# Handing gathers to the stage whose target lies 4, 7, 10 or 13 pieces behind the release of their buffer, in place of 15

## The chip, the cores and the metric

The kernel runs on one core of a Trainium2 chip. The metric is the time of one execution on the device, in microseconds (us); lower is better. TensorE (PE) multiplies, VectorE (DVE) and ScalarE (ACT) work element by element, GpSimd (POOL) here issues indirect DMAs, and SyncE (SP) issues the plain DMAs.

## What is computed

The reference is a two-layer network on an image batch of 2 x 64 x 64 pixels with 256 channels. Layer 0 is a deformable attention: each pixel takes, for each of 8 groups of channels, 9 samples at positions that the pixel itself determines, and each sample is bilinear, from 4 corners. Layer 1 is an attention over the 4096 tokens of an image, and then a routed feed-forward layer with 8 experts.

```python
x = x + _L0_conv_ref(_gn(x), ...)             # qkv, depthwise conv, offsets, then per group g:
#   k_list.append(_flow_warp(k_map[:, sl], off) * mask[:, None])   9 samples, 4 corners each
#   attn = softmax(qh . k); out = attn . v; out @ proj_w + proj_b
t = _to_tokens(x)
t = t + _L1_attn_ref(_ln_t(t), ...)           # three-tap convs to q, k, v; 8 heads, 4096 keys
t = t + _L1_ffn_ref(_ln_t(t), ...)            # gate, sort by expert, two matmuls, back
```

## The kernel before

**Tiles, groups and buffers.** Layer 0's sampling works on 64 tiles of 128 pixels (two images of 32 tiles). A tile has 8 groups, and each group has one buffer in SBUF, `slot[g]`, that holds the 9 samples of this group for one tile. A group is filled by `gather` (L652 to L663): 9 indirect DMAs, which POOL issues one after the other on line L661. Below, "9.6" means group 6 of tile 9. The gather of 9.6 may start when VectorE has read 8.6 out of the same buffer for the last time, in `values` (L759), which raises the semaphore `values_made`; POOL waits for it.

**Pieces.** VectorE's share of a tile is cut into 30 numbered pieces (`PIECES = 2 * HALF`, `HALF = 15`), two half tiles of four groups each. In a half tile, pieces 0 to 7 multiply the gathered keys with q (L707, which waits for the gather) and sum them (L713), 8 to 10 make the softmax, and 11 to 14 are the four `values` (L759), one for each group. So group j of a half tile is released at piece 11 + j of that half, and its next contents are first read 19 + j pieces after that.

**Stages.** The sampling is not a stage of its own. It runs inside other stages, as a passenger: the maps and the tables of image 1, the projections to q, k and v, and the attention of layer 1. Their order is M (maps of image 1), P00, A00, T (tables of image 1), P01, A01, P02, A02, P03, A03, P10, A10, P11, A11, P12, A12, P13, A13: P is a projection (`stage_project`), A an attention (`stage_attention`), the digits are the image and the quarter of its tokens. After them come the stages of mixing, routing and experts. In M, T, P and A the programs of PE, ACT, DVE and SP interleave their own work with so many pieces of the sampling. Every stage has a target, the number of pieces that are to be done when it ends:

| M | P00 | A00 | T | P01 | A01 | P02 | A02 | P03 | A03 | P10 | A10 | P11 | A11 | P12 | A12 |
|---|---|---|---|---|---|---|---|---|---|---|---|---|---|---|---|
| 282 | 315 | 370 | 522 | 555 | 715 | 795 | 1060 | 1093 | 1462 | 1495 | 1550 | 1583 | 1743 | 1776 | 1932 |

A projection of P02's kind first catches up: its tokens must have been sampled before they are projected, so that it begins with 47 pieces (715 to 762) and then runs the usual 33 beside its own work.

**POOL.** In each of these stages POOL has nothing to do but gathers, and its whole program for the stage is a list of groups, made when the kernel is built: `sa.pool(pool, upto)`, with the target of the stage. A group goes to the first stage whose target is at least 15 pieces behind the release of its buffer:

```python
todo = [j for j in range(self.done["POOL"], B * TILES * G) if self.freed(j) + HALF <= target]
```

Here `freed(j)` is the piece that releases the buffer, counted from the start, so that 8.6, piece 30 x 8 + 15 + 11 + 2 = 268, gives 283 for 9.6. Within the stage POOL takes its list in order, each group as soon as the group before is issued and its buffer is free.

**The end of a stage.** `Stage.__exit__` (L72 to L75) and the block's own exit put barriers of all engines between two stages: no engine starts the next stage before each of them has finished this one. Gathers that are in flight may land in the next stage.

Of the kernel before, what the change touches and what calls it, by code (L numbers as in the profile page):

```python
# [13 lines left out]
B, H, W, C = 2, 64, 64, 256  # L14
N = H * W
CH = C // P
TILES = N // P
G, K, HC = 8, 9, C // 8
# [23 lines left out]
HALF = 15  # L42
# [53 lines left out]
def prepare_weights(nc, stack, block, d, s, keep):  # L96
# [19 lines left out]
    @block.gpsimd  # L116
    def _(pool):
        pool.memset(offset_w.taps[:, :, :], 0.0).then_inc(zeroed, 1)
        pool.memset(zeros[:, :], 0.0).then_inc(blank, 1)

        pool.wait_ge(blank, 1)
        for i in range(FILLS):
            pool.dma_start(s["buf"].rearrange("(i p r) n -> i p (r n)", i=FILLS, p=P)[i], zeros[:, :]).then_inc(blanked, 16)
# [23 lines left out]
    def end(pool):  # L147
        pool.wait_ge(blanked, 16 * FILLS)
# [4 lines left out]
def stage_maps(nc, d, s, keep):  # L153

    with Stage(nc) as stack:
# [65 lines left out]
        @block.gpsimd  # L221
        def _(pool):
            for t in pad:
                pool.memset(t[:, :, :], 0.0).then_inc(pad_free, 1)
            for t in outq:
                pool.memset(t[:, :, :], 0.0).then_inc(edges, 1)
            for t in outkv:
                pool.memset(t[:, :], 0.0).then_inc(edges, 1)
            end_of_weights(pool)
# [329 lines left out]
class Sampling:  # L559
# [106 lines left out]

    def pool(self, pool, target):

        todo = [j for j in range(self.done["POOL"], B * TILES * G) if self.freed(j) + HALF <= target]
        for j in todo:  # L670
            self.gather(pool, j // G, j % G)
        self.done["POOL"] += len(todo)

    def freed(self, j):

        n, g = divmod(j, G)
        return self.PIECES * (n - 1) + HALF * (g // 4) + 11 + g % 4
# [2095 lines left out]
```

## Time and profile before

| | |
|---|---|
| time, median of 3 runs | 9894.29 us (9891.74 to 9895.19) |
| the profiled execution: time, span | 9903.69 us, 9901.9 us |
| PE, DVE, POOL, ACT busy | 75%, 54%, 52%, 38% of the span |
| gathers (L661) | 4608 DMAs, 4898.6 us of POOL |
| DMA | 1304.36 MB, 132 GB/s over the span |

The span is that of the instructions of one execution on the chip; the time is measured around it. Shares of busy time are averages over some twenty stages that have different limits, so that they don't tell what a change of the stages' seams does. "Idle before" is the time in which an engine had nothing to run ahead of an instruction, and "<-" names what ended that time.

### The profile page before, as it was taken

The page shows a single profiled execution, that of the slowest core. Times are in us where ns is not written, and L with a number is a line of the kernel's source. Part 1 is how long each engine was busy: PE and PEld are TensorE (multiplying, and loading weights), DVE is VectorE, ACT ScalarE, POOL GpSimd, SP SyncE. Part 2 cuts the span into 40 slices and gives each one's busy share as a digit, 9 for nine tenths or more (in the row PEclk, how much of TensorE's full clock was granted, in tenths as well). Part 3 has the DMA queues.
Part 4 walks back from the last instruction along what each step waited for, and adds up shares of the span by engine and source line. Part 5 has one row for each costly group of instructions (what it writes and reads, how often), then busy time and mean ns, then how long its engine had stood idle before and what let it go on. Part 6 is the DMA issues. An engine that isn't in the chain of part 4 may idle for free. (4 is left out here: it accounts for less than half of the span.)

```text
span 9901.9 us, 94070 instructions
## 1 busy us (share of the span) xinstructions
PE 7447.2 (75%) x30874; PEld 4048.0 (41%) x30874; DVE 5366.8 (54%) x10195; ACT 3744.3 (38%) x5459; POOL 5156.4 (52%) x4864
## 2 busy tenths in 40 slices
PE   7723233754795599968999976996999699989699
PEld 3612122453343244434444433443444244435466
DVE  6555554565565466656666655664653366644233
ACT  2100000410363166625666522661666155541222
POOL 1068786677676767766777765776730000001222
PEclk9866666876898699988999978997999799998899
DMA  3843334576553544445445355545431311116221
GB/s 127 295 153 111 113 108 154 169 267 216 162 152 100 183 130 139 141 154 148 133 146 153 116 175 160 157 132 172 139 94 37 102 33 50 43 29 167 82 70 55
DMA packets 652453, 1304.36 MB, mean 132 GB/s; under 512 B 176820, under 2 KB 385995, under 8 KB 637329
## 3 DMA queue, kind: packets, MB, share of 16 engines
q0 software_dynamic: 234240, 639.57, 21.2%
q1 hardware_dynamic: 399312, 583.50, 19.3%
q10 hardware_dynamic: 18432, 75.51, 1.9%
q8 instruction: 238, 3.90, 0.2%
q14 instruction: 231, 1.88, 0.1%
HBM read 1003.44 MB, written 299.88 MB: 132 GB/s over the span
## 5 line engine op out<-in xcount | busy, mean ns | idle before, releaser
L661 POOL DMA_INDIRECT sa_slot<-s_table,sa_rec x4608 | 4898.6, 1063 | 2371.8 <-issue 1418.1
L1669 DVE CUSTOM_DVE_ANT_0 a_above<-a_late,a_above 128x512 f32<-128x512 f32 x1600 | 1101.7, 689 | 1440.1 <-PE a_late L1521 1334.6
L1601 ACT ACTIVATE a_p<-a_s 128x1024 f32<-128x1024 f32 x1600 | 1628.9, 1020 | 121.1 <-PE a_s L1559 119.3
L1610 ACT ACTIVATE a_above<-a_diff 128x512 f32<-128x512 f32 x1600 | 956.7, 598 | 1758.9 <-PE a_diff L1509 1499.9
L1576 PE MATMUL a_ctx<-a_p,a_v 128*64 128x512 f32 x6400 | 1559.8, 608 | 82.2 <-issue 81.8
L816 PE MATMUL sa_sums<-keep_ident,sa_vals 128*128 128x128 f32 x4608 | 678.5, 297 | 776.1 <-DVE sa_vals L759 776.0
L1559 PE MATMUL a_s<-a_q,a_k 98*128 98x512 f32 x3200 | 1046.0, 410 | 0.0
L707 DVE TENSOR_TENSOR sa_slot<-sa_slot,sa_q 128x1152 f32<-128x1152 f32 x512 | 693.0, 1354 | 627.9 <-DMA sa_slot<-s_table,sa_rec 627.9
L816 PEld LDWEIGHTS sa_sums<-keep_ident,sa_vals 128*128 128x128 f32 x4608 | 608.1, 155 | 865.6 <-DVE sa_vals L759 792.3
L1509 PE MATMUL a_diff<-a_kd,a_q 96*128 96x512 f32 x1600 | 724.4, 453 | 303.6 <-DMA a_q<-s_q 263.4
L1521 PE MATMUL a_late<-a_k,a_q 96*128 96x512 f32 x1600 | 813.6, 509 | 147.0 <-DVE a_pair_max L1669 144.6
L2174 POOL MEMSET x_ctx<- 128x2 f32 x2 | 0.2, 104 | 1589.3 <-POOLq L75 1589.3
L1576 PEld LDWEIGHTS a_ctx<-a_p,a_v 128*64 128x64 f32 x6400 | 400.3, 137 | 819.3 <-issue 686.8
L1521 PEld LDWEIGHTS a_late<-a_k,a_q 96*128 96x128 f32 x1600 | 318.3, 199 | 1018.4 <-issue 626.1
L1995 DVE TENSOR_REDUCE a_chunk_max<-a_max 128x1 f32<-128x512 f32 x896 | 552.7, 680 | 309.2 <-PE a_max L1871 309.1
L713 DVE TENSOR_REDUCE sa_dots<-sa_slot 128x36 f32<-128x1152 f32 x512 | 690.7, 1349 | 6.7
L759 DVE TENSOR_TENSOR sa_vals<-sa_slot,sa_corner 128x1152 f32<-128x1152 f32 x512 | 681.0, 1354 | 1.7
L1559 PEld LDWEIGHTS a_s<-a_q,a_k 98*128 98x128 f32 x3200 | 583.3, 192 | 126.1 <-ACT a_p L1601 29.2
L1946 ACT ACTIVATE a_p<-a_s 128x1024 f32<-128x1024 f32 x448 | 454.8, 1024 | 452.6 <-PE a_s L1904 447.6
L1178 PE MATMUL p_c<-p_hT,p_w 128*128 128x512 f32 x1152 | 525.4, 615 | 14.8 <-DVE p_lo L1263 12.2
L1509 PEld LDWEIGHTS a_diff<-a_kd,a_q 96*128 96x128 f32 x1600 | 321.9, 201 | 417.6 <-DMA a_q<-s_q 265.2
L1871 PE MATMUL a_max<-a_k,a_q 96*128 96x512 f32 x896 | 378.8, 476 | 87.7 <-DMA a_q<-s_q 44.1
(283 smaller groups left out, 7883.1 us busy)
## 6 DMA issues: line engine op xcount, KB each, us to landing
sa_slot<-s_table,sa_rec POOLq DMA_INDIRECT x4608, 3.3
s_table<-t_rows ACTq DMA_DIRECT2D x64, 1024.0 KB, 7.5
a_q<-s_q SPq DMA_DIRECT2D x160, 384.0 KB, 4.3
s_part<-a_o SPq DMA_DIRECT2D x160, 256.0 KB, 2.3
t_qwin<-s_dwq SPq DMA_DIRECT2D x64, 512.0 KB, 7.1
t_kvwin<-s_dwkv SPq DMA_DIRECT2D x64, 386.0 KB, 12.0
a_kd<-s_kd SPq DMA_DIRECT2D x128, 192.0 KB, 4.9
a_o<-s_part SPq DMA_DIRECT2D x96, 256.0 KB, 2.8
```

The source lines that it names most:

```text
L661: pool.indirect_dma_start(out=self.slot[g][:, k, :, :, :].rearrange("p c a n -> p (c a n)"), out_offset=None, in_=self.s["table"][n // TIL ...
L707: t.inc(dve.tensor_tensor(k, k, q, ALU.mult))
L713: t.inc(dve.tensor_reduce(self.dots[g // 4][:, g % 4, :, :].rearrange("p k c -> p (k c)"), k, AX_X, ALU.add))
L759: dve.tensor_tensor(self.vals[:, :, j * HC:(j + 1) * HC], v, w.to_broadcast([P, 4 * K, HC]), ALU.mult)\
L816: mm = pe.matmul(self.ps_sum[i], self.vals[:, j, :], self.keep.ident[:, :], start=(j == 0), stop=(j == 4 * K - 1), is_transpose=True)
L1509: pe.matmul(self.ps_diff, self.q[run.n % self.QR][0:3 * HD, t * P:(t + 1) * P], self.kd_tile(run.head, g)[:, :], start=True, stop=True).th ...
L1521: pe.matmul(self.ps_late, self.q[run.n % self.QR][0:3 * HD, t * P:(t + 1) * P], self.k[run.head % self.KR][0:3 * HD, at:at + CHUNK], start ...
L1559: mm = pe.matmul(self.ps_s[slot % 2][:, i * CHUNK:(i + 1) * CHUNK], self.k[run.head % self.KR][:, kb * P:(kb + 1) * P], self.q[run.n % sel ...
L1576: mm = pe.matmul(self.ps_ctx[i * 2 * HD:(i + 1) * 2 * HD, :], self.v_and_ones(run.head, kb), self.p[slot % P_SLOTS][:, i * CHUNK:(i + 1) * ...
L1601: act.activation(self.p[slot % P_SLOTS][:, :], self.ps_s[slot % 2], ACT.Exp, scale=float(HD) ** -0.5).then_inc(self.exped, 1)
L1610: act.activation(self.above[slot % n][:, :], self.ps_diff, ACT.Relu).then_inc(self.diff_got, 1)
L1669: dve.tensor_tensor_reduce(above, self.ps_late, above, 1.0, LOWEST, ALU.add, ALU.max, self.pair_max[:, t, j:j + 1]).then_inc(self.late_got, 1)
```

## The change

One condition is replaced. A group now goes to the first stage whose target is at least 4, 7, 10 or 13 pieces behind the release of its buffer, for the first to the fourth group of a half tile; before, it was 15 for each.

```diff
-        todo = [j for j in range(self.done["POOL"], B * TILES * G) if self.freed(j) + HALF <= target]
+        todo = [j for j in range(self.done["POOL"], B * TILES * G) if self.issued(j) <= target]
         for j in todo:
             self.gather(pool, j // G, j % G)
         self.done["POOL"] += len(todo)
+
+    def issued(self, j):
+
+        return self.freed(j) + 4 + 3 * (j % 4)
```

No instruction is added or removed, and the order of the gathers is the same. Only the places change at which POOL's one long list is cut into stages. The first piece that reads a group lies 19 to 22 pieces behind its release, so that every group is still handed over in the stage that reads it, or in an earlier one.

## Rows read from the trace of the kernel before

**Rows 1.** Profile page, costliest groups: gathers; count, busy us, mean ns, idle before

```profile
L661 POOL DMA_INDIRECT sa_slot<-s_table,sa_rec x4608 | 4898.6, 1063 | 2371.8 <-issue 1418.1
```

**Rows 2.** Waits of DVE for gathers in M, T, P02: us, times, longest

```profile
DVE sa_slot L707 <- DMA sa_slot<-s_table,sa_rec: 410.5, 63, 9.2
...
DVE sa_slot L707 <- DMA sa_slot<-s_table,sa_rec: 117.4, 21, 10.1
...
DVE sa_slot L707 <- DMA sa_slot<-s_table,sa_rec: 90.7, 12, 9.2
```

**Rows 3.** Timeline around the end of M: start, us, engine, line, idle before

```profile
1549.23 1.36 DVE L759 TENSOR_TENSOR sa_vals<-sa_slot,sa_corner 128x1152 f32<-128x1152 f32 x1
...
1564.21 0.95 POOL L661 DMA_INDIRECT sa_slot<-s_table,sa_rec  x1 [0.30 <-issue]
...
1575.27 0.14 DVE L1230 MEMSET p_va<- 128x32 f32 x2 [24.69 <-PEq L75]
```

**Rows 4.** Timeline of POOL: first gather of twelve stages, idle before it; P00 first

```profile
1575.48 0.94 POOL L661 DMA_INDIRECT sa_slot<-s_table,sa_rec  x1 [10.33 <-POOLq L75]
...
1719.39 0.94 POOL L661 DMA_INDIRECT sa_slot<-s_table,sa_rec  x1 [25.99 <-POOLq L75]
...
1918.57 0.94 POOL L661 DMA_INDIRECT sa_slot<-s_table,sa_rec  x1 [34.49 <-POOLq L75]
...
2431.96 0.94 POOL L661 DMA_INDIRECT sa_slot<-s_table,sa_rec  x1 [10.33 <-POOLq L75]
...
3115.95 0.94 POOL L661 DMA_INDIRECT sa_slot<-s_table,sa_rec  x1 [31.29 <-POOLq L75]
...
3415.18 0.94 POOL L661 DMA_INDIRECT sa_slot<-s_table,sa_rec  x1 [16.42 <-POOLq L75]
...
4306.71 0.94 POOL L661 DMA_INDIRECT sa_slot<-s_table,sa_rec  x1 [21.88 <-POOLq L75]
...
5690.88 0.94 POOL L661 DMA_INDIRECT sa_slot<-s_table,sa_rec  x1 [7.77 <-POOLq L75]
...
5828.51 0.94 POOL L661 DMA_INDIRECT sa_slot<-s_table,sa_rec  x1 [46.51 <-POOLq L75]
...
6031.72 0.94 POOL L661 DMA_INDIRECT sa_slot<-s_table,sa_rec  x1 [8.96 <-POOLq L75]
...
6170.84 0.94 POOL L661 DMA_INDIRECT sa_slot<-s_table,sa_rec  x1 [46.77 <-POOLq L75]
...
6719.80 0.95 POOL L661 DMA_INDIRECT sa_slot<-s_table,sa_rec  x1 [7.46 <-POOLq L75]
```

**Rows 5.** Timeline of POOL: gather of 11.4 in A00

```profile
1781.66 0.94 POOL L661 DMA_INDIRECT sa_slot<-s_table,sa_rec  x1 [15.62 <-DVE sa_vals L759]
```

**Rows 6.** Timeline, releases and gathers of 13.0 in T, 51.0 in A10, 54.4 in A11

```profile
1953.55 3.90 DVE L759 TENSOR_TENSOR sa_vals<-sa_slot,sa_corner 128x1152 f32<-128x1152 f32 x3
...
1965.01 0.95 POOL L661 DMA_INDIRECT sa_slot<-s_table,sa_rec  x1 [0.30 <-issue]
...
5907.05 1.35 DVE L759 TENSOR_TENSOR sa_vals<-sa_slot,sa_corner 128x1152 f32<-128x1152 f32 x1
...
5926.27 0.95 POOL L661 DMA_INDIRECT sa_slot<-s_table,sa_rec  x1 [0.30 <-issue]
...
6301.84 1.35 DVE L759 TENSOR_TENSOR sa_vals<-sa_slot,sa_corner 128x1152 f32<-128x1152 f32 x1
...
6316.35 0.95 POOL L661 DMA_INDIRECT sa_slot<-s_table,sa_rec  x1 [0.30 <-issue]
```

**Rows 7.** Timeline of DVE: last four releases in A02, P00, P10 and P11

```profile
4268.05 5.17 DVE L759 TENSOR_TENSOR sa_vals<-sa_slot,sa_corner 128x1152 f32<-128x1152 f32 x4
...
1698.35 5.16 DVE L759 TENSOR_TENSOR sa_vals<-sa_slot,sa_corner 128x1152 f32<-128x1152 f32 x4
...
5781.18 5.16 DVE L759 TENSOR_TENSOR sa_vals<-sa_slot,sa_corner 128x1152 f32<-128x1152 f32 x4
...
6127.48 5.16 DVE L759 TENSOR_TENSOR sa_vals<-sa_slot,sa_corner 128x1152 f32<-128x1152 f32 x4
```

## The prediction

> **What bounds the kernel now.** The change moves POOL's gathers across the seams between stages, so three views matter: what a gather costs POOL, which stage waits for gathers at all, and who ends each stage.
>
> First the page's group of gathers. One gather takes 1.063 us on the mean and is followed by 0.31 us of issue (1418.1 us over 4608), so a group of nine costs POOL 9 x 1.371 = 12.3 us [rows 1]. Where VectorE is quiet it is 0.95 + 0.30, so 11.2 us for a group [rows 3].
>
> Then the waits. VectorE waits for gathers in three stages: 410.5 us in M, 117.4 in T and 90.7 in P02 [rows 2]. In the other stages a gather is there before it is read, and a stage that gets a group earlier can't become shorter by it.
>
> Last the seams. At the end of M VectorE is done at 1549.23 + 1.36 = 1550.6 us, POOL issues until 1565.2, and VectorE's first instruction of P00 comes at 1575.27, after 24.69 us of idle time that POOL's queue ended [rows 3]. The whole core waits for POOL there. POOL itself is idle for 10.33 us between its last gather of M and its first of P00 [rows 4]: that is what a seam costs after the last gather, even where nobody else is late. The rows of the first gather of each stage give this idle time for every seam. The five shortest are 7.46 to 10.33 us, mean 9.0 (ends of M, T, A03, A10, A11) [rows 4]: there POOL is last, or as late as the last. Elsewhere it is 16 to 47 us, and what exceeds 9.0 is room: POOL is through before the others.
>
> **The change, part by part.** Which groups move follows from the targets. M ends at 282. 9.6 and 9.7 have their buffers released at pieces 268 and 269, and at 15 behind, 283 and 284, they went to P00. Now they ask for 268 + 10 = 278 and 269 + 13 = 282, and go to M. The same sum at every seam gives the groups that pass it forward: M 2, P00 1, A00 3, T 2, P01 1, A01 3, P02 1, A02 3, P03 1, A03 2, P10 3, A10 2, P11 3, A11 1, P12 2; 30 in all. Each is nine DMAs that POOL issues before the barrier instead of after it; SP's queue is not touched. I price a group at 11.5 us, between 11.2 and 12.3 and nearer to the first, since most of them now stand where VectorE has done its sampling of the stage.
>
> Two things can happen at a seam. The stage before it gets longer by what doesn't fit into the room, where the group's release lies ahead of POOL's last gather: n x 11.5 + 9.0 less the idle time now. And the stage behind it begins with so many groups done, a head start that is worth something only while POOL paces that stage.
>
> Tails without a head start. POOL's list in P00 begins one group earlier, but in A00 POOL waits 15.62 us for VectorE's release of 11.4 [rows 5]; such waits for a release eat a head start whole, and A01, A02 and A03 have them too (four stages with one pattern).
> - M: POOL is last, 2 x 11.5 = +23.0.
> - A00: 34.5 + 9.0 - 34.49 = +9.0. A01: 34.5 + 9.0 - 31.29 = +12.2. A02: 34.5 + 9.0 - 21.88 = +21.6 [rows 4]. The releases are in time: in A02 the first of the four begins at 4268.05 [rows 7], and POOL's last gather ends at 4306.71 - 21.88 = 4284.8.
> - A03: POOL is as late as the last, +23.0.
> - P00: its group, 11.0, is released at 1698.35 + 1.35 = 1699.7 [rows 7], 19.7 us ahead of the first gather of A00. It needs 11.5 + 9.0 = 20.5, so +0.8, and P01 is its twin: together +1.6.
> - P11: three groups from 6127.48 + 1.35 = 6128.8 [rows 7] to 6163.3, 7.5 us ahead of 6170.84, so +1.5. P10: from 5782.5 to 5817.0, 11.5 us ahead of 5828.51, so nothing; P03 and P12 also find room. What hides these groups is the projection's last stores, which follow VectorE's last piece; without that cover P10 and P11 would cost 34.5 each.
>
> Stages with a head start. How much of it is kept is the smallest gap between a release and its gather, since POOL can't run further ahead than that.
> - T: 13.0 is released at 1953.55 + 1.35 = 1954.9 and issued at 1965.0 [rows 6], so 10.1 of 34.5 us are kept, and the tail is 23.0: +12.9.
> - A10: 51.0 is released at 5908.4 and issued at 5926.3 [rows 6]: 17.9 kept, tail 23.0, +5.1.
> - A11: 54.4, 6303.2 and 6316.35 [rows 6]: 13.2 kept, tail 11.5, -1.7.
> - P02: it begins with a catch-up in which VectorE waits for nearly every group (12 times, 90.7 us [rows 2]), so all three groups count: -34.5. Its own tail: 11.5 + 9.0 - 16.42 = +4.1 [rows 4]. Together -30.4.
>
> Sum: 23.0 + 9.0 + 12.2 + 21.6 + 23.0 + 1.6 + 1.5 + 12.9 + 5.1 - 1.7 - 30.4 = +77.8 us. Against the profiled execution, 9903.69, that is 9981.5; it is 9.4 us above the median of the runs, 9894.29, and the same difference gives 9972 there.
>
> The 9.0 us after the last gather carry much of this. The row of a gather ends at 1565.16 and the seam is over only 10.33 us later, with VectorE long done [rows 3, 4]. The Trainium skill says why a row's end is not the end of a gather: in Perfetto Trace Analysis, section DMA Instruction — SWDGE (GPSIMD), it reports that the profiled end of a DMA issued by GpSimd is that of descriptor generation, not of the movement of data. Who took the row's end for the end of the stage would leave 9.0 out at A00, A01, A02 and all of the small tails, and come to 9894 + 44 = 9938; the trace speaks for the seam's full cost.
>
> **Bounds.** There are 18 groups in the tails that cost. At 11.2 us the sum falls by 5, at 12.3 it rises by about 14. The cost of a seam, 7.46 to 10.33 instead of 9.0, enters in seven of the seams with room: some 9 us either way. So the forecast's own range is +60 to +100 us, 9955 to 9995.
>
> **Rivals.** *Stores of the projections are slowed (slower still).* P00 with ten groups took 1719.39 - 1575.48 = 143.9 us, P10 and P11 with eight 137.6 and 139.1 [rows 4]: 2.8 us for a group more. Groups that now come late in a projection run beside its last stores: 1 + 1 + 1 + 1 + 3 + 3 + 2 = 12, so up to +34 on top, 9894 + 78 + 34 = 10006. For it: projections end on their stores. Against it: their totals hardly change (10 to 9, 11 to 9, 8 to 9). This decides if a late group costs as much as an average one.
>
> *The next stage gives the tail back (no change).* The gathers are the same 4608, so a stage that starts late could end on time. Price: the tails come off, about 0, 9894. For it: P02 shows that it can be so. Against it: only three stages have VectorE waiting for gathers [rows 2], and two of these are entered from a seam that the head start crosses.
>
> *POOL's idle time is filled (faster).* POOL paces the sampling, and its seams hold idle time [rows 4]. If a stage could end without POOL, the tails would be free, and the head starts remain: -34.5 - 10.1 - 17.9 - 13.2 = -75.7, 9819. It decides at one place: whether a stage's end waits for POOL. At the end of M it does, for 24.69 us [rows 3]. The Trainium skill (Perfetto Trace Analysis, section What "DMA-bound" means) counts a DMA-issuing engine whose track is solid with DMA slices as a bound of its own, and by that rule work moved into POOL's idle time should be a gain; in the row of 13.0's gather POOL's track is solid, 0.30 us between slices [rows 6], but not at the seams.
>
> **How the numbers follow.** Forecast 0.73, stores 0.16, given back 0.05, filled 0.04, anything else 0.02. The predicted time is the forecast's, 9972. The range takes the forecast's own, reaches up to the stores' case, 10006, and goes 10 us below the forecast's lower end, for a seam that costs less than the cheapest shown: 9945 to 10006. Given back and filled are left out. A difference of 0.2%, 20 us, is about what a measurement of this kernel can tell from no change. Faster by more than that 0.05, within it 0.06, slower 0.89.
>
> **What would show it.** The idle time ahead of the first gather falls to 7 to 11 us at the seams behind M, P00, A00, T, P01, A01, P02, A02, A03, A10, P11 and A11, with the other engines idle until POOL is done. VectorE's waits for gathers in P02 fall from 90.7 to about 56 us, in 9 waits, and in T by about 10; in M they stay at 410. A00, A01, A02 and A03 are longer by 9 to 23 us, P02 shorter by 30. Wrong would be: attention stages of the old length (the end doesn't wait for POOL, or the tail after a gather is shorter), T shorter than before (a head start kept whole), or projections longer by over 5 us (stores).

## The result and the profile after

The changed kernel takes 9972.30 us (median of 8 runs, 9967.13 to 9987.42); the kernel before took 9893.13 us beside it (median of 8, 9877.33 to 9896.96). The ratio is 1.0084, 95% interval 1.0073 to 1.0095: 79 us slower, where +77.8 was forecast.

The profiled execution after has a span of 9983.6 us, 81.7 more. POOL does the same work: the page's group of gathers says 4893.8 us in 4608 gathers, against 4898.6 [rows 1]. What changed is where POOL stands idle. First its waits over the whole span (what it waited for: us, times, longest):

```profile
POOL sa_slot L661 <- issue: 1386.2, 4550, 0.3
POOL sa_slot L661 <- DMA sa_q<-s_qpix: 488.8, 1, 488.8
POOL sa_slot L661 <- DVE sa_vals L763: 424.7, 42, 33.9
POOL sa_slot L661 <- POOLq L75: 160.4, 15, 19.3
```

Before, the third line was 137.6 us in 23 waits and the fourth 323.5 in 14; the fifteenth seam, the one in front of A01, stands under "issue" there, with 26.1 us. So 189 us of idle time left the seams (323.5 + 26.1 - 160.4), and 287 us appeared as waits for the release of a buffer. POOL comes to a stage's groups earlier and then waits for VectorE there.

The timeline around the end of M (start, us, engine, line, idle before), which answers to [rows 3]:

```profile
1546.05 1.36 DVE L763 TENSOR_TENSOR sa_vals<-sa_slot,sa_corner 128x1152 f32<-128x1152 f32 x1
...
1583.55 0.95 POOL L661 DMA_INDIRECT sa_slot<-s_table,sa_rec  x1 [0.30 <-issue]
...
1591.67 0.14 DVE L1234 MEMSET p_va<- 128x32 f32 x2 [44.26 <-PEq L75]
```

VectorE's idle time at this seam was 24.69 us and is 44.26: two groups more of POOL's, with the other engines standing by.

The first gather of a stage and POOL's idle time before it, in the order A00, T, P01, A01, P02, A02, P03, A03, P10, A10, P11, A11, P12, A12; the first line is P00:

```profile
1591.95 0.94 POOL L661 DMA_INDIRECT sa_slot<-s_table,sa_rec  x1 [7.45 <-POOLq L75]
...
1732.44 0.94 POOL L661 DMA_INDIRECT sa_slot<-s_table,sa_rec  x1 [10.98 <-POOLq L75]
...
1940.61 0.95 POOL L661 DMA_INDIRECT sa_slot<-s_table,sa_rec  x1 [7.44 <-POOLq L75]
...
2466.88 0.94 POOL L661 DMA_INDIRECT sa_slot<-s_table,sa_rec  x1 [9.66 <-POOLq L75]
...
2609.16 0.94 POOL L661 DMA_INDIRECT sa_slot<-s_table,sa_rec  x1 [10.79 <-POOLq L75]
...
3163.74 0.94 POOL L661 DMA_INDIRECT sa_slot<-s_table,sa_rec  x1 [10.43 <-POOLq L75]
...
3431.67 0.94 POOL L661 DMA_INDIRECT sa_slot<-s_table,sa_rec  x1 [9.74 <-POOLq L75]
...
4342.30 0.94 POOL L661 DMA_INDIRECT sa_slot<-s_table,sa_rec  x1 [8.93 <-POOLq L75]
...
4483.96 0.94 POOL L661 DMA_INDIRECT sa_slot<-s_table,sa_rec  x1 [10.33 <-POOLq L75]
...
5743.82 0.94 POOL L661 DMA_INDIRECT sa_slot<-s_table,sa_rec  x1 [7.46 <-POOLq L75]
...
5888.11 0.94 POOL L661 DMA_INDIRECT sa_slot<-s_table,sa_rec  x1 [16.51 <-POOLq L75]
...
6095.91 0.94 POOL L661 DMA_INDIRECT sa_slot<-s_table,sa_rec  x1 [8.19 <-POOLq L75]
...
6245.61 0.94 POOL L661 DMA_INDIRECT sa_slot<-s_table,sa_rec  x1 [12.77 <-POOLq L75]
...
6798.26 0.94 POOL L661 DMA_INDIRECT sa_slot<-s_table,sa_rec  x1 [10.40 <-POOLq L75]
...
6942.44 0.94 POOL L661 DMA_INDIRECT sa_slot<-s_table,sa_rec  x1 [19.33 <-POOLq L75]
```

The same view of the kernel before has three more rows than [rows 4] shows, the first gathers of A01, A03 and A12:

```profile
2576.22 0.94 POOL L661 DMA_INDIRECT sa_slot<-s_table,sa_rec  x1 [26.12 <-issue]
...
4451.26 0.94 POOL L661 DMA_INDIRECT sa_slot<-s_table,sa_rec  x1 [15.35 <-POOLq L75]
...
6858.10 0.95 POOL L661 DMA_INDIRECT sa_slot<-s_table,sa_rec  x1 [39.99 <-POOLq L75]
```

Two things are to be read here. The idle times of 22 to 34 us at the ends of A00, A01 and A02 have become 7 to 10 us: POOL is now last there too. And the difference of two neighbouring starts is, to within 0.5 us, the length of a stage. A00, for example, took 1918.57 - 1719.39 = 199.2 us [rows 4] and takes 1940.61 - 1732.44 = 208.2 us. All of them, with the forecast of each step, from barrier to barrier in the two traces:

| stage | forecast | measured | | stage | forecast | measured |
|---|---|---|---|---|---|---|
| M | +23.0 | +20.6 | | A10 | +5.1 | +4.6 |
| A00 | +9.0 | +8.9 | | A11 | -1.7 | +3.6 |
| T | +12.9 | +12.8 | | P00, P01 | +1.6 | -3.3, -1.5 |
| A01 | +12.2 | +14.5 | | P03 | 0 | -3.0 |
| P02 | -30.4 | -31.3 | | P10 | 0 | **+6.7** |
| A02 | +21.6 | +19.0 | | P11 | +1.5 | **+10.6** |
| A03 | +23.0 | +20.4 | | P12 | 0 | **+5.9** |

The stages with a forecast other than the projections' come to +73.1 (forecast +74.7), the six small projections to +15.4 (forecast +3.1). M starts 4.2 us earlier in the second trace, and the stages behind P13 take 2.5 us less, which makes up the span's +81.7.

VectorE's waits for gathers in M, T and P02 (us, times, longest), which answer to [rows 2]:

```profile
DVE sa_slot L711 <- DMA sa_slot<-s_table,sa_rec: 409.0, 61, 9.2
...
DVE sa_slot L711 <- DMA sa_slot<-s_table,sa_rec: 108.1, 20, 9.8
...
DVE sa_slot L711 <- DMA sa_slot<-s_table,sa_rec: 56.5, 8, 9.1
```

P02 falls from 90.7 to 56.5 us, T by 9.3, M not at all.

### The profile page after: what moved, and what is told of

Read it like the earlier page. It is cut to its first block and busy times, and to the rows that moved or that the text cites. A ratio compares the mean times of both kernels' runs of the same rounds, so it can differ in the third digit from the quotient of the medians.

```text
span 9983.6 us, 94070 instructions
## 1 busy us (share of the span) xinstructions
PE 7440.0 (75%) x30874; PEld 4040.7 (40%) x30874; DVE 5363.7 (54%) x10195; ACT 3744.4 (38%) x5459; POOL 5152.1 (52%) x4864
## 5 line engine op out<-in xcount | busy, mean ns | idle before, releaser
L661 POOL DMA_INDIRECT sa_slot<-s_table,sa_rec x4608 | 4893.8, 1062 | 2460.1 <-issue 1386.2
L1182 PE MATMUL p_c<-p_hT,p_w 128*128 128x512 f32 x1152 | 527.1, 617 | 12.9 <-DVE p_lo L1267 10.3
## 6 DMA issues: line engine op xcount, KB each, us to landing
t_kvwin<-s_dwkv SPq DMA_DIRECT2D x64, 386.0 KB, 10.5
```

The costliest lines, as they stand in the source:

```text
L661: pool.indirect_dma_start(out=self.slot[g][:, k, :, :, :].rearrange("p c a n -> p (c a n)"), out_offset=None, in_=self.s["table"][n // TIL ...
```

## The experiments

The theory: a group handed over at the end of M, T or an attention lengthens that stage as soon as POOL's room is used up, and it comes back only where VectorE waits for gathers. The rival left open by the result: groups that come late in a projection slow its stores. The first two runs split the change between these. In both, `STAGES` is the list of the stages' names in their order. Each time is compared with runs of the kernel before that stood beside it, 9881.43 us for the first four experiments and 9882.23 for the others. The lengths of stages given below are differences from the one trace of the kernel before. A stage that an experiment leaves alone differs from that trace, too: by up to 2.6 us in a projection, 3.5 in T and the attentions, and 5 in M. One difference of that size shows nothing by itself.

**The new rule at M, T and the attentions only.** `EARLY` is M, T and all A; the projections keep 15.

```diff
-        todo = [j for j in range(self.done["POOL"], B * TILES * G) if self.issued(j) <= target]
+        behind = self.issued if STAGES[self.stage] in EARLY else lambda j: self.freed(j) + HALF
+        todo = [j for j in range(self.done["POOL"], B * TILES * G) if behind(j) <= target]
+        self.stage += 1
```

> The new rule at the ends of M, T and the attention stages only; projections keep 15. Tails theory (a stage's end waits for POOL's last gather and a seam of 7.5 to 10.3 us behind it): M +21 to +23, A00 +9, T +13, A01 +12 to +15, A02 +19 to +22, A03 +20 to +23, and A10 +23 and A11 +11.5, which now get no head start; P02 -34.5, with no tail of its own. Together about +100. Stores theory (each gather in a projection slows its stores, 2.8 us for a group): the projections P00, P01, P03, P10, P11 and P12 hold 1 to 3 groups fewer, and become shorter by 2 to 6 us each, in all -15 to -34, so +66 to +85. Given back: 0.

Measured: 9966.82 us against 9881.43, ratio 1.0085 (1.0071 to 1.0098), +85 us. That total alone does not separate the two; the stages do. All six small projections became shorter, by 5.3, 4.6, 6.0, 2.2, 1.7 and 0.7 us (P00, P01, P03, P10, P11, P12), since groups left their early part and none came late; in P10 to P12 that is within what these stages differ by anyway. A10 grew by 23.6 us and A11 by 13.1: without groups from P10 and P11 their tails of two groups and one are paid in full, as the forecast's terms say (23.0 and 11.5). A00 +9.6, A01 +12.1, A02 +22.8, A03 +22.9 and P02 -36.3 repeat the theory's prices. M (+15.4) and T (+10.2) came out below theirs, 21 to 23 and 13.

**The new rule at the projections only.** The same edit with `EARLY` the P stages.

> The new rule at the ends of the projections only. Tails theory alone: groups that pass these seams find room, P00 and P01 +1, P02 +4, P11 +1.5; the head starts shorten A10 by 2 to 3 (then SP ends it) and A11 by 13; together about -7. Stores theory: each projection holds 1 to 3 groups more than before, all of them late, so P10 and P11 +7 to +11, P12 about +6, the others about +3, and the sum is +15 to +30. This run tells the two apart by its sign.

Measured: 9901.56 us, ratio 1.0022 (1.0013 to 1.0031), +20 us. That is the sign that the stores' theory named. P00 +2.6, P01 +2.7, P03 +5.5, P10 +8.5, P11 +8.1, P12 +5.2: together 32.6 us for eleven late groups, 3.0 us each. In P00, P01 and P03 POOL's own end may have a part in it (its idle time before the next first gather falls to 10.4 to 10.7 us); in P10, P11 and P12 POOL still stands idle for 15 to 22 us at the end, and 21.8 us for eight groups are 2.7 each. So the rival's mechanism is there. A10 and A11, which get three groups each and pass none on late, are 5.0 and 5.8 us shorter. For A11 13 were expected; POOL waits 25.6 us for releases there, so that less of the head start is kept. Where the projections' time arises is seen on SP. The stretch from 5790 to 5826 us holds the last stores of P10 in both kernels, whose first gathers of P10 start at 5690.88 and 5691.24 us. The view by windows (stretch, us, busy time of PE, PEld, DVE, ACT, POOL, granted clock, DMA share, GB/s) of the kernel before:

```profile
5790.00:5826.00 36.00, 7.02 (x55) 5.89 (x53) 10.33 (x14) 1.62 (x3) 0.00 (x0) 0.64 0.34 126
```

and with late groups in the projections:

```profile
5790.00:5826.00 36.00, 7.10 (x55) 5.89 (x53) 10.97 (x14) 1.62 (x3) 22.45 (x23) 0.63 0.49 183
```

PE, DVE and ACT do nearly the same in both. POOL now issues gathers there, and the share of the DMA engines that is busy rises from 0.34 to 0.49. SP's queue in the same stretch (start, us that the issue took, tile), before:

```profile
5798.19 8.98 SPq L1137 DMA_DIRECT2D s_kd<-p_diff_lo  x1
5807.21 4.93 SPq L1137 DMA_DIRECT2D s_kd<-p_diff_hi  x1
```

with late groups in the projections:

```profile
5802.40 12.41 SPq L1146 DMA_DIRECT2D s_kd<-p_diff_lo  x1
5814.86 6.51 SPq L1146 DMA_DIRECT2D s_kd<-p_diff_hi  x1
```

and the rows of the same two stores in the changed kernel:

```profile
5852.56 12.72 SPq L1141 DMA_DIRECT2D s_kd<-p_diff_lo  x1
5865.33 6.51 SPq L1141 DMA_DIRECT2D s_kd<-p_diff_hi  x1
```

With the new rule at the tails only, these two rows are 8.98 and 4.93 us again. So it is the late gathers that hold up the issue of the last stores, by 5.0 us in these two rows of P10 alone. The Trainium skill (DMA: Bandwidth & Descriptors, section Issuing engines are not separate DMA queues) says that transfers started by the scalar, sync or gpsimd engine run on the same 16 engines and interleave; these rows agree with it.

**Three groups more at A01 only.** From here on the kernel before is edited: each stage takes the list that it had, and `SHIFT` names the stages whose list ends so many groups later (or earlier, if negative).

```diff
-        todo = [j for j in range(self.done["POOL"], B * TILES * G) if self.freed(j) + HALF <= target]
+        on_time = [j for j in range(B * TILES * G) if self.freed(j) + HALF <= target]
+        todo = range(self.done["POOL"], len(on_time) + SHIFT.get(STAGES[self.stage], 0))
+        self.stage += 1
```

Here `SHIFT = {'A01': 3}`.

> Three groups more at the end of A01 and nothing else. Tails theory: A01 +12 to +15, P02 -34.5, so -20 to -22, faster than both kernels. Given back (a tail is made good in any next stage, and P02 is nothing special): 0 as well as for any other seam. Stores theory says nothing here: P02 hands on the same groups.

Measured: 9857.24 us, ratio 0.9972 (0.9962 to 0.9982), -24 us. A01 is 10.0 us longer, somewhat less than expected: the seam behind it took 6.75 us. P02 is 36.1 shorter. VectorE's waits for gathers in P02:

```profile
DVE sa_slot L716 <- DMA sa_slot<-s_table,sa_rec: 56.0, 8, 9.0
```

That is the figure of the changed kernel, 56.5: of all thirty groups that the change moves, these three account for the gain in P02.

**Later at M and T.** The opposite of the change: `SHIFT = {'M': -2, 'P00': -2, 'T': -2, 'P01': -2}`.

> The other way round: two groups fewer at the ends of M and T, where POOL is last by some 23 us, handed to P00 and P01, and these hand two of theirs on to A00 and A01, which wait for POOL nowhere. Tails theory: M and T end 22.5 to 23.4 us earlier each, the projections hold as many groups as before, and A00 and A01 have room: -45 to -47. Given back: 0. A loss would mean that VectorE waits in P00 or P01 for 9.4 and 17.4, which it reads some 25 us after the start; a group takes 13 us there.

Measured: 9825.76 us, ratio 0.9941 (0.9928 to 0.9955), -56 us, more than the 45 to 47 expected. The end of M:

```profile
1533.85 0.95 POOL L664 DMA_INDIRECT sa_slot<-s_table,sa_rec  x1 [0.30 <-issue]
1542.45 1.36 DVE L768 TENSOR_TENSOR sa_vals<-sa_slot,sa_corner 128x1152 f32<-128x1152 f32 x1
1545.07 0.14 DVE L1239 MEMSET p_va<- 128x32 f32 x2 [1.27 <-PEq L77]
```

POOL is through before VectorE, whose idle time at the seam falls from 24.69 us [rows 3] to 1.27. That is 23.4 of M's 29.6 us; the rest lies in front of the seam, where M came out 2 to 5 us shorter in the experiments that don't touch it, too. T is 23.8 us shorter. The price of taking these groups later is small: VectorE now waits for gathers 2.7 us in P00 and 3.7 in P01, and both keep their length (-1.6, +0.1).

**Fewer late groups in the projections.** `SHIFT = {'P00': -2, 'P01': -2, 'P02': -2, 'P03': -3}`.

> The rule of before (15), but P00, P01, P02 and P03 hand two, two, two and three groups fewer, the late ones, to the attention stage behind them, which has room for them at its end. No tail and no head start changes. Tails theory alone: 0. Stores theory: a late group costs a projection some 2 to 3 us by slowing its stores, so each of the four is shorter by 4 to 9 us, together -18 to -28.

Measured: 9856.31 us, ratio 0.9975 (0.9966 to 0.9984), -26 us. P00 -6.6, P01 -6.3, P02 -5.4, P03 -8.3: 26.6 us for nine groups, 3.0 each, the same price as above with the other sign. POOL was idle for 15 to 26 us at these seams, more than the 9 that a seam takes (the rows of A00 and A02 in [rows 4], and those of A01 and A03 above), so that a tail can't be what was saved. The attentions behind them had room for what was handed on, except A03, where POOL was as late as the last [rows 4]: it is 3.4 us longer, against 0.5 to 0.8 in the experiments that leave it alone.

**Two groups more at A00 only.** `SHIFT = {'A00': 2}`, run once, against the forecast's step that T keeps only 10 us of any head start.

> Two groups more at the end of A00, which has room for them (34.5 us of idle, of which the seam itself takes 9 and the groups 23). A00 keeps its length within 2 us. T begins with two groups done: if a head start is kept only up to the smallest gap between a release and its gather, T is shorter by 10 us; if it is kept whole, by 23; if it is given back, 0.

Measured: 9868.78 us, a single run, so without an interval. In its profile A00 is +1.4 and T -9.6; T is 1.3 to 3.1 us shorter in the experiments that leave it alone, too. VectorE's waits for gathers in T were 117.4 us in 21 waits [rows 2] and are

```profile
DVE sa_slot L716 <- DMA sa_slot<-s_table,sa_rec: 105.3, 19, 9.9
```

Two groups are 23 us of POOL's time, and some 7 to 10 were kept.

**By each seam's own limit.** What the runs say together: fewer groups at M and T, fewer late ones in P00 to P03, A11 and P12, more at A00 (one, for which there is room) and A01. `SHIFT = {'M': -2, 'P00': -2, 'A00': 1, 'T': -2, 'P01': -2, 'A01': 3, 'P02': -2, 'P03': -3, 'A11': -1, 'P12': -1}`.

> Each seam by what its rows say, counted against the kernel before. Fewer where POOL is last: M -2, T -2, A11 -1. More where the next stage waits for gathers and the room is there: A01 +3, and A00 +1, which gives T its 10 us of head start. Fewer late groups in the projections: P00, P01 and P02 -2, P03 -3, P12 -1. Tails theory: M -23, T -23 and -10, A01 +12 to +15, P02 -35, A11 -11, together about -87. With the stores another -10 to -20 (P02 and P03 alone hold fewer groups in all). So -85 to -107; given back would be 0.

Measured: 9787.77 us against 9882.23, ratio 0.9907 (0.9893 to 0.992), -94 us. It beats both kernels. M -26.0, T -35.6, A01 +14.3, P02 -39.6, P03 -8.0, A11 -11.0. POOL's waits, which answer to the first fence of the result:

```profile
POOL sa_slot L664 <- POOLq L77: 355.8, 15, 48.0
POOL sa_slot L664 <- DVE sa_vals L768: 25.0, 7, 5.8
```

POOL is idle at the seams for no less time than in the kernel before (355.8 us against 349.6, with the 26.1 in front of A01), and the kernel is faster: an engine that is through before the others at a seam costs nothing there.

## Why the prediction was right or wrong

- **POOL last at the ends of M, A00, A01, A02, A03: right.** +83.4 us in the five against +88.8 forecast. The idle time before the next first gather is 7.4 to 10.4 us at each, as it said. What is off are the seams themselves, 9.0 for all: A01, with the same three groups more, is +14.5 at a seam of 10.43 us, and +12.1 and +10.0 in the first and third experiments at 6.75. M's +20.6 for 23.0 can't be read so closely, as M is only +15.4 in the first experiment at the same seam of 7.45.
- **What a seam consists of.** The prediction took the size from rows, and gave beside it that a gather's row ends before its data have moved. In the kernel before, at the end of M, the data account for little of it. The view by windows (columns as above) behind the last gather, whose row ends at 1565.16:

```profile
1565.16:1567.00 1.84, 0.00 (x0) 0.00 (x0) 0.00 (x0) 0.00 (x0) 0.00 (x0) 0.50 0.28 82
1567.00:1574.00 7.00, 0.00 (x0) 0.00 (x0) 0.00 (x0) 0.00 (x0) 0.00 (x0) 0.50 0.00 0
```

In the last 7 us no DMA moves anything. The trace also holds the instructions of the barrier, which the views do not list: the whole core waits for POOL's `DRAIN` (L72), which ends at 1574.04, 8.9 us after the row; the last packet of the gathers ended 1.7 us after the row. In P13, where POOL issues nothing, the same instruction lasts 0.03 us.
- **The head start of T: right.** POOL waits 26.25 us there for a release (below), so that of 34.5 us 8.3 are kept (10.1 forecast). Of two groups given alone to A00 some 7 to 10 us were kept, which fits a limit of T's own.
- **P02: right.** -31.3 against -30.4, in 8 waits where about 9 were named; A01's three groups alone make it, with M and T as they were.
- **A10: right. A11: the wrong sign.** Forecast -1.7, measured +3.6. The trace gives both parts. POOL waits 17.82 and 6.28 us for releases in A11, so that 10.4 of 34.5 us are kept and not 13.2; these stand 29 and 84 us behind the first gather of A11, where the forecast had the narrowest place at 54.4, 146 us behind it [rows 4, 6]. And the seam behind A11 takes 10.40 us where it took 7.46, which is 2.9 more.

POOL's gathers in T and in A11 that waited for a release, in the changed kernel's timeline:

```profile
1977.78 1.31 POOL L661 DMA_INDIRECT sa_slot<-s_table,sa_rec  x1 [26.25 <-DVE sa_vals L763]
...
6274.37 0.95 POOL L661 DMA_INDIRECT sa_slot<-s_table,sa_rec  x1 [17.82 <-DVE sa_vals L763]
...
6329.87 1.94 POOL L661 DMA_INDIRECT sa_slot<-s_table,sa_rec  x1 [6.28 <-DVE sa_vals L763]
```

- **The projections: the step that failed.** "What hides these groups is the projection's last stores, which follow VectorE's last piece", and so P10, P03 and P12 were priced at nothing and P11 at +1.5. POOL was indeed through in time at P10 to P12, with 12.8 to 19.3 us of idle time before the next gather (behind P11 7 to 11 were named). But the cover is not free: the stores became longer, by about 3 us for each late group. P10, P11 and P12 together grew by 23.1 us in place of 1.5, each by more than the 5 us that the prediction named as a sign of the stores. The forecast had this as a rival, with 2.8 us for a late group, which is the size measured.
- **Why that rival's +34 did not come on top.** The argument held against it, that the totals hardly change (10 to 9, 11 to 9, 8 to 9), was half of an answer. A group that leaves the early part of a projection shortens it too: by 2.0 to 2.7 us in P00, P01 and P03, and by 0.7 to 1.1 in P10 to P12, which is too little to be shown (the first experiment, by two, two, three, two, two and one groups). So P00, P01 and P03, which lose two or three groups for one that comes late, came out 7.8 us shorter, and P10 to P12, which gain one more than they lose and at a late group's price, longer. Adding the first two experiments stage by stage gives -2.7, -1.9, -0.5, +6.4, +6.4, +4.5 for P00, P01, P03, P10, P11, P12, against -3.3, -1.5, -3.0, +6.7, +10.6, +5.9 measured; 4 us of P11 stay unexplained.
- **The sum.** +77.8 forecast, +79 measured in the medians. That it is so close is luck: misses cancelled. In the two traces the projections took 12.3 us more than forecast, the other stages 1.6 less, M began 4.2 us earlier, and the stages behind the sampling took 2.5 less; M alone, with the same groups, differs by 5 us between the changed kernel and the first experiment.
- **The other two rivals fell.** Nothing was given back beyond the head starts that were named: A00 to A03 stayed longer by 9 to 20 us each. And a stage's end does wait for POOL: the tails filled POOL's idle time at the seams, and the core paid for it.

## What to carry to other kernels

Where an engine runs a list that is cut by barriers, price the cut seam by seam: work moved ahead of a barrier costs its full time where that engine is last there, nothing while there is room, and comes back only in a stage that waits for that work, up to the nearest place where the engine has to wait for a release. One rule for all seams mixes gains and losses: moving groups forward paid at A01 and cost at M, T, A02 and A03, and choosing by seam turned +79 us into -94. DMAs that "fit beside" the last stores of a stage are not free even when the issuing engine is done in time; look at how long the stores take to issue with and without them.

## What the runs showed of the hardware

- A seam takes POOL 6.8 to 10.5 us after its last gather where nobody else is later, and the figure of one seam changes between runs: 10.3 us at the end of M in the kernel before and in four experiments that leave this seam alone, 7.5 us in the changed kernel and in the first experiment. Most of it is POOL's `DRAIN` at the barrier. At the ends of M, T and A00 to A11 in the nine traces (72 seams) it ends 5.21, 5.94, 6.68, 7.41, 8.15 or 8.88 us after the last gather's row, to within 0.01 us and with one exception (6.85), in steps of some 0.73 us; the last packet of the gathers ended 1.6 to 2.8 us after that row. What chooses the step stayed open.
- Nine gathers of 128 rows each, issued by POOL while SP's stores of a projection run, lengthen these by about 3 us when they come in the last third of the projection, added or taken away; a group taken from its early part gave 2.0 to 2.7 us back in P00, P01 and P03.
